# Stage 0 of a graph kernel rearranged: aggregation ahead of the z products, kv math and builds spread, two changes in VectorE's opening list

### Which function is being tuned?

```python
xn = _layernorm(x)                                     # 3125 x 256
agg = segment_sum(xn[src], dst, num_segments=3125)     # 103125 edges
h = relu(agg @ W_rel + b_rel + xn @ W_root)            # 512 wide
i, f, g, o = split(h @ W_ih.T + b_ih + b_hh, 4)
c = sigmoid(i) * tanh(g)
gnn = (sigmoid(o) * tanh(c)) @ W_fc + b_fc
# mix: per head of 32 columns, over all nodes
k, v = _ln(xn, kln), _ln(xn, vln)                      # scaled by 1 / (std + eps)
kv = einsum('nd,ne->de', k, v) / N
mix = xn @ kv + xn
x = x + gnn + mix
x = x + ffn(_layernorm(x))                             # 8 experts, top 2
```

### Which lines change?

Transposes and aggregation of stage 0 come in TensorE's list ahead of the z products; the first part of stage 0 hands them on. The low part of the transposed rows is made on VectorE between the third and fourth z chunk. The kv math is cut: its first part runs before the stages and signals kv_read, and three parts follow the cells of stage 0, with kv_ready awaited before fc. The first six builds of stage 0 leave the aggregation: one stands between the w_root and w_rel products, two behind w_rel, and of the others up to three a turn. In VectorE's opening list the low half of w_fc comes after the edge counting, and the scaling of the head sums goes to ScalarE. Tiles and semaphores are renamed and moved in memory (cut here).

```diff
--- before.py
+++ after.py
@@ -66,6 +66,7 @@
 RING = 4
 EARLY = 6
 LATE = [[[6], [7], []], [[8], [9], []], [[10], [11], []], [[12], [13], []]]
+LATE0 = [[[3], [4], [5]], [[6], [7], [8]], [[9], [10], [11]], [[12], [13], []]]
 COARSE = 275
 COLS = EDGES // TILE
 FEW = COLS // COARSE
@@ -136,6 +137,11 @@
 def rounds(tiles, its):
 
     return [it for it in its if it < tiles * ROUNDS // TPG]
+
+
+def late_of(g, turn, q):
+
+    return (LATE if g else LATE0)[turn][q]
 
 
 def ring_at(parity, it):
...
@@ -701,7 +712,7 @@
 
             pool.wait_ge(st_xn, 96)
             for c in range(5):
-                pool.wait_ge(head_sum, c + 1)
+                pool.wait_ge(head_mean, c + 1)
                 v = xs_chunk(c).rearrange("p b (h c) -> p (b h) c", c=HEADC)
                 g_.tensor_tensor(v, v, head[:, 0, c * 5 * HEADS:(c + 1) * 5 * HEADS].unsqueeze(
                     2).broadcast_to([P, 5 * HEADS, HEADC]), ALU.subtract).then_inc(head_dev, 1)
@@ -837,7 +848,17 @@
                               gen[b][:, :].rearrange("p (k n) -> p k n", k=HC),
                               ACT.Copy).then_inc(wih_hi, 1)
 
+            def mean(c):
+                act.wait_ge(head_sum, c + 1)
+                heads = slice(c * 5 * HEADS, (c + 1) * 5 * HEADS)
+                a_.activation(head[:, 0, heads], head[:, 2, heads], ACT.Copy,
+                              scale=1.0 / HEADC).then_inc(head_mean, 1)
+
+            mean(0)
+            mean(1)
             for c in range(5):
+                if c < 3:
+                    mean(c + 2)
                 for i in range(GATES * c // 5, GATES * (c + 1) // 5):
                     take_w(i)
                 square_chunk(c)
@@ -846,17 +867,32 @@
             a_.activation(head[:, 1, :], head[:, 2, :], ACT.Sqrt,
                           scale=1.0 / (HEADC - 1)).then_inc(head_std, 1)
 
-            def stage(s):
+            def take_xnT(s):
                 n = s.n
                 for k in range(KC):
                     u = Use(s, f"xnT{k}")
                     act.wait_ge(u.ready, u.turn)
                     a_.activation(xnT[0][:, k, 0:n], u.bank[:, 0:n], ACT.Copy).then_inc(xn_hi, 1)
-                for it in rounds(s.build_tiles, range(EARLY)):
-                    take_count(s.g + 1, 1 - s.parity, it)
+
+            def take_agg(s):
+                n = s.n
                 act.wait_ge(agg_ready, s.g + 1)
                 a_.activation(agg[0][:, 0, 0:n], ps_agg[0][:, 0:n], ACT.Copy)
                 a_.activation(agg[0][:, 1, 0:n], ps_agg[1][:, 0:n], ACT.Copy).then_inc(agg_hi, 1)
+
+            take_xnT(Stage(0, 0, 0, TPG, TPG, False))
+
+            def stage(s):
+                n = s.n
+                if s.g == 0:
+                    take_agg(s)
+                    for it in range(3):
+                        take_count(1, 1, it)
+                else:
+                    take_xnT(s)
+                    for it in rounds(s.build_tiles, range(EARLY)):
+                        take_count(s.g + 1, 1 - s.parity, it)
+                    take_agg(s)
                 for i in range(HC):
                     u = Use(s, f"h{i}")
                     act.wait_ge(u.ready, u.turn)
@@ -881,7 +917,7 @@
                         act.wait_ge(u.ready, u.turn)
                         a_.activation(gate[:, j % 2, q, 0:n], u.bank[:, 0:n], f,
                                       bias=bg[:, q * HC + j:q * HC + j + 1]).then_inc(u.free, 1)
-                        for it in rounds(s.build_tiles, LATE[j][q]):
+                        for it in rounds(s.build_tiles, late_of(s.g, j, q)):
                             take_count(s.g + 1, 1 - s.parity, it)
                     act.wait_ge(c_ready, s.g * HC + j + 1)
                     a_.activation(cell[:, j % 2, 1, 0:n], cell[:, j % 2, 0, 0:n],
@@ -982,7 +1018,20 @@
                                         start=it == 0 and q == 0,
                                         stop=it == SRC_BLOCKS - 1 and q == 1)
                 if it == SRC_BLOCKS - 1:
-                    ins.then_inc(agg_ready, 1)
+                    ins.then_inc(agg_ready if s.g else agg_early, 1)
+
+            def send_xnT(s):
+
+                pe.wait_ge(ld_rows[s.parity], (s.pair + 1) * 32)
+                for k in range(KC):
+                    u = Use(s, f"xnT{k}")
+                    if u.before:
+                        pe.wait_ge(u.free, u.before)
+                    for v in range(s.tiles):
+                        ins = t_.transpose(u.bank[:, v * TILE:(v + 1) * TILE],
+                                           xn_row[:, s.parity, v, k * P:(k + 1) * P],
+                                           ident[0:TILE, 0:TILE])
+                    ins.then_inc(u.ready, 1)
 
             send_tables(0)
             for it in range(ROUNDS):
@@ -1015,6 +1064,12 @@
             for b in range(BANKS):
                 pe.wait_ge(pro_free[b], len(PRO[b::BANKS]))
 
+            s0 = Stage(0, 0, 0, TPG, TPG, False)
+            send_xnT(s0)
+            pe.wait_ge(xnl_ready, 5)
+            pe.wait_ge(cnt_taken, ROUNDS + 2)
+            for it in range(SRC_BLOCKS):
+                aggregate(s0, it)
 
             for c in range(5):
                 pe.wait_ge(z_ready, c + 1)
...
@@ -1065,23 +1122,26 @@
 
             def stage(s):
                 n, ne = s.n, s.even
-
-                pe.wait_ge(ld_rows[s.parity], (s.pair + 1) * 32)
-                for k in range(KC):
-                    u = Use(s, f"xnT{k}")
-                    if not (isinstance(u.before, int) and u.before == 0):
-                        pe.wait_ge(u.free, u.before)
-                    for v in range(s.tiles):
-                        ins = t_.transpose(u.bank[:, v * TILE:(v + 1) * TILE],
-                                           xn_row[:, s.parity, v, k * P:(k + 1) * P],
-                                           ident[0:TILE, 0:TILE])
-                    ins.then_inc(u.ready, 1)
-
-                pe.wait_ge(cnt_taken, s.g * ROUNDS + (s.tiles * ROUNDS // TPG + 2))
-                if not (isinstance(s.g, int) and s.g == 0):
+                if s.g == 0:
+                    with pe.If(runs_pe > 0):
+
+                        pe.wait_ge(ld_extra, 16)
+                        for k in range(KC):
+                            for v in range(s.tiles):
+                                ins = t_.matmul(ps_agg[k][:, v * TILE:(v + 1) * TILE],
+                                                extra[:, v, k * P:(k + 1) * P],
+                                                ident[0:TILE, 0:TILE], start=v == 0,
+                                                stop=v == s.tiles - 1)
+                        ins.then_inc(agg_redone, 1)
+                        pe.wait_ge(agg_redone, 1)
+                    pe.wait_ge(agg_early, 1)
+                    pe.sem_inc(agg_ready, 1)
+                else:
+                    send_xnT(s)
+                    pe.wait_ge(cnt_taken, s.g * ROUNDS + (s.tiles * ROUNDS // TPG + 2))
                     pe.wait_ge(agg_lo, s.g)
                 early = rounds(s.build_tiles, range(EARLY))
-                for it in range(SRC_BLOCKS):
+                for it in range(SRC_BLOCKS if s.g else 0):
                     if it % 3 == 2 and 0 < it // 3 <= len(early):
                         build(s.g + 1, 1 - s.parity, it // 3 - 1)
                     if it == 1:
@@ -1097,8 +1157,8 @@
 
                 u = Use(s, "xnT1")
                 pe.wait_ge(u.free, u.turn)
-                if isinstance(s.g, int) and s.g == 0:
-                    pe.wait_ge(kv_ready, 1)
+                if s.g == 0:
+                    pe.wait_ge(kv_read, 1)
                 hs = [Use(s, f"h{i}") for i in range(HC)]
                 for i, u in enumerate(hs):
                     if not (isinstance(u.before, int) and u.before == 0):
@@ -1107,6 +1167,8 @@
                         mm3(nc, u.bank[:, 0:ne],
                             (w_root[0][:, k, i * P:(i + 1) * P], w_root[1][:, k, i * P:(i + 1) * P]),
                             (xnT[0][:, k, 0:ne], xnT[1][:, k, 0:ne]), k == 0, False)
+                if s.g == 0:
+                    build(1, 1, 0)
                 pe.wait_ge(agg_lo, s.g + 1)
                 for i, u in enumerate(hs):
                     for k in range(KC):
@@ -1115,6 +1177,9 @@
                                    w_rel[1][:, k, i * P:(i + 1) * P]),
                                   (agg[0][:, k, 0:ne], agg[1][:, k, 0:ne]), False, k == KC - 1)
                     ins.then_inc(u.ready, 1)
+                if s.g == 0:
+                    build(1, 1, 1)
+                    build(1, 1, 2)
 
                 def gates(j):
                     for q in range(3):
@@ -1155,6 +1220,8 @@
                 else:
                     pass_turn("rank")
 
+                if s.g == 0:
+                    pe.wait_ge(kv_ready, 1)
                 for v in range(s.tiles):
                     u = Use(s, f"fc{v}")
                     pe.wait_ge(u.free, u.before)
@@ -1371,24 +1438,22 @@
```

(141 more changed lines are left out.)

### What does the profiler show before the change?

The page is one execution under the profiler, slowest core; times in us unless marked ns, Lnnn a source line. Parts: engine busy times, 40 slices in busy tenths (PEclk is TensorE's granted clock), DMA queues, the critical chain, the costliest instruction groups (busy, mean ns, idle before and its releaser), DMA issues.

```text
span 1137.0 us, 24630 instructions
## 1 busy us (share of the span) xinstructions
PE 1013.5 (89%) x8618; PEld 973.6 (86%) x8619; DVE 683.2 (60%) x1798; ACT 527.7 (46%) x1259; POOL 307.2 (27%) x342
## 2 busy tenths in 40 slices
PE   1635899999999999999999999955999999999997
PEld 1325799999999999999999999955999999999997
DVE  6986656766566666656666664442555545555554
ACT  4622253443534344353434434323666566666664
POOL 5140000102020210202021010231636655637623
PEclk9956899999999999999999999967999999999999
DMA  8432001101010100101010110405474563664622
GB/s 258 122 111 65 2 1 28 29 20 47 1 47 2 47 23 26 47 1 47 1 47 15 34 33 6 140 23 183 107 193 99 125 191 78 149 164 102 154 35 37
DMA packets 66317, 80.75 MB, mean 71 GB/s; under 512 B 9335, under 2 KB 57825, under 8 KB 66109
## 3 DMA queue, kind: packets, MB, share of 16 engines
q1 hardware_dynamic: 40924, 48.87, 14.4%
q0 software_dynamic: 25312, 30.80, 12.3%
HBM read 58.16 MB, written 22.37 MB: 71 GB/s over the span
## 4 chain that ended last, share of the span: by engine, by line
PE 71%; DVE 10%; DMA 6%; issue 4%; POOL 4%; ACT 4%; SPq 1%; POOLq 0%; DVEq 0%; PEldq 0%; ACTq 0%
PE bank L264 16%; PE bank L266 15%; PE bank L265 15%; PE bank L979 10%; PE bank L969 9%; DMA x_blk<-rows_d 2%; ACT h L866 2%; DVE oh_k L1322 2%; PE bank L1024 1%; ACT hTh L869 1%; DVE oh_a L1322 1%; POOL w2l L1863 1%; POOL e_w2l L1863 1%; PE bank L1978 1%; POOL out L1880 1%
## 5 line engine op out<-in xcount | busy, mean ns | idle before, releaser
L264 PE MATMUL bank<-hTh,w_ihh 128*128 128x250 f32 (+1 forms) x624 | 187.3, 300 | 5.3 <-DVE hTl L1639 4.6
L2054 DVE TENSOR_TENSOR gTl<-bank,gTh 128x256 fp32r<-128x256 f32 x224 | 94.9, 424 | 144.0 <-ACT gTh L1952 144.0
L266 PE MATMUL bank<-hTh,w_ihl 128*128 128x250 f32 (+1 forms) x624 | 174.9, 280 | 0.0
L265 PE MATMUL bank<-hTl,w_ihh 128*128 128x250 f32 (+1 forms) x624 | 174.2, 279 | 0.0
L802 ACT ACTIVATE counts<-bank 128x450 f16<-128x450 f32 x175 | 95.5, 547 | 133.0 <-PE bank L969 126.9
L969 PE MATMUL bank<-oh_k,oh_a 125*128 125x225 f16 x1050 | 138.8, 269 | 16.5 <-DVE oh_k L1322 16.4
L979 PE MATMUL bank<-counts,xn 128*128 128x250 f16 (+1 forms) x1300 | 149.6, 267 | 2.4 <-issue 2.4
L1322 DVE TENSOR_TENSOR oh_k<-iota_row,k_tab 125x1356 f16<-125x1356 f16 x175 | 149.8, 856 | 0.0
L741 POOL DMA_INDIRECT rows_d<-rows,posu x50 | 64.6, 1292 | 312.5 <-DVE posu L1617 243.9
L1946 ACT ACTIVATE bank<-bank,colsT 128x256 f32<-128x256 f32 x224 | 100.1, 447 | 100.5 <-PE bank L266 80.5
L979 PEld LDWEIGHTS bank<-counts,xn 128*128 128x128 f16 x1300 | 123.1, 98 | 13.8 <-issue 2.7
(11 more groups left out here) (261 smaller groups left out, 2603.0 us busy)
## 6 DMA issues: line engine op xcount, KB each, us to landing
e_raw_e<-in_L_ffn_W SPq DMA_DIRECT2D x16, 512.0 KB, 6.9
raw_e<-in_L_ffn_W SPq DMA_DIRECT2D x16, 512.0 KB, 6.7
x_blk<-rows_d SPq DMA_DIRECT2D x29, 260.0 KB
w1h<-in_L_ffn_W POOLq DMA_DIRECT2D x4, 1024.0 KB, 9.6
w2h<-in_L_ffn_W POOLq DMA_DIRECT2D x4, 1024.0 KB, 11.9
raw<-in_L_gnn_W_ih SPq DMA_DIRECT2D x6, 512.0 KB, 3.8
e_w1h<-in_L_ffn_W POOLq DMA_DIRECT2D x3, 1024.0 KB, 9.5
e_w2h<-in_L_ffn_W POOLq DMA_DIRECT2D x3, 1024.0 KB, 12.6
```

The lines of the kernel that those rows point to most:

```text
L264: nc.tensor.matmul(out, lh, rh, start=start, stop=False)
L265: nc.tensor.matmul(out, lh, rl, start=False, stop=False)
L266: return nc.tensor.matmul(out, ll, rh, start=False, stop=stop)
L2054: v_.tensor_tensor(gT[1][:, m, :], g32[m % 2][:, 0:SLOTS], gT[0][:, m, :], ALU.subtract).then_inc(gl_ready, 1)
```

### How fast was the old version?

| | us |
|---|---|
| median of three runs | 1139.79 (1139.17 to 1139.85) |
| the profiled execution | 1138.59 |
| its span | 1137.0 |
| TensorE busy (matmul) | 1013.5 (89%) |
| VectorE busy | 683.2 (60%) |
| ScalarE busy | 527.7 (46%) |
| GpSimd busy | 307.2 (27%) |

### What was expected?

VectorE and its load chain bound the opening, TensorE from stage 0 on. Root products 18 us earlier, less 12 given back in stage 0, leaves 6: 1134.0 us, range 1128.0 to 1139.0; faster by over 0.2%: 0.78.

### What happened to the run time?

Faster: a run takes 0.65% less time than it did.

The changed kernel took 1133.40 us (median of 11 runs, 1132.06 to 1139.58) against 1139.85 us before (11 runs, 1138.24 to 1150.08). The ratio is 0.9935, 95% interval 0.9907 to 0.9964: 6.45 us less by the medians. Both medians lie in the lower group, that of before as its slowest run. By the medians of the groups the change gives 6.5 us in the lower and 10.0 in the upper. The trace of before is of the first kind and the trace of after (1138.72 us, span 1137.0) of the second, so their equal spans say nothing; their stages are compared instead.

What follows compares the result with a forecast made beforehand.

Steps and rivals of the forecast that it cites:

- The opening list gives 7 us: VectorE's opening: counting fills the 2.8 us w_fc wait, 4.4 us of scalings go to ScalarE; w transposes about 7 us earlier.
- The opening's gain is spent on the aggregation; the order carries what is won: Before stage 0: z waits some 9 us for the aggregation, ending near 113.3 against 113.9; root products come 18 us earlier.
- Builds moved into stage 0 cost 3.5 us, the cold start of the root products 2 us: Stage 0, TensorE: six builds formerly between aggregation steps come later, 6 x 0.59 = 3.5 us; root products start cold, 2 us.
- ScalarE takes counts 1 and 2 before the h tiles: 3.4 us of idle time: Stage 0: ScalarE takes these counts first and their builds stand behind all h products, about 3.4 us of new idle time.
- VectorE delays the last builds and kv: 3 us: Stage 0: VectorE has 14 one-hots, the cells and kv math in some 35 us, delaying last builds and kv about 3 us.
- A lead at the second stage reaches the end: Behind stage 0, unstated: the 6 us left after stage 0 were forecast as the whole gain, with no term for later loss.

Runs made afterwards that it cites:

- second set of runs: The changed kernel once more with no edit, beside the kernel before: 10 runs, 1131.67 to 1140.38 us, ratio 0.9936 (0.9903 to 0.9968).
- last trace of the changed kernel: The changed kernel run once more with no edit, for one more trace of its end: one run, 1133.52 us, span 1131.9.

### Why was the prediction right, and where it was not?

The kernel became faster by 6.45 us (1139.85 to 1133.40), forecast were 5.8 (1134.0), so time and direction held. That the size came out so close is partly luck: the times of either kernel fall into two groups, the median of before is the slowest of its six lower runs, and with one more run in the upper group it would have been 1145.7 us. Group by group the change gave 6.5 and 10.0 us here, 5.0 and 7.1 in a second set of runs. The main cause is the shorter opening: with the two changes in VectorE's opening list alone, the second stage began 5.0 us earlier and the run's two groups of times fell by 4.6 to 4.8 us; with the new order of TensorE's list, the cut kv math and the spread builds alone, the second stage began 2.2 us earlier and the groups fell by 1.1 to 1.7 us. Both together gave 8.4 us at the second stage in the first trace (8.6 and 6.2 in two repeats of the same kernel). The two parts are thus told apart to about 2 us, the spread of those repeats. Neither part alone is clear of noise in its median (ratios 0.9934 to 1.0007 and 0.9943 to 1.0021); that the opening carries most rests on the traces and on the groups, which agree.

- **The opening list gives 7 us.** Right that everything comes earlier, a little large, and the cost of the scalings was mostly a wait and not their work. Moving the edge counting into the wait for w_fc took 2.6 of its 2.8 us away, and the head sums ran back to back in 7.0 us where with the scalings between them they took 11.7. Of the five scalings before, the first ran while GpSimd was idle and took 0.18 us; the other four took 1.03 to 1.12 us, and each ended as GpSimd's running subtraction did (the first of these four ended at 70.36, and the subtraction of 2.34 us that GpSimd began at 67.97 at 70.31). So some 3.5 of their 4.4 us were a wait for GpSimd, and it did not wholly leave: a sum of 128 x 12 behind them, 171 ns before, took 1904 ns, since GpSimd's subtraction now ran beside it: VectorE began it at 70.12, and it ended at 72.02, as GpSimd's third block did (four blocks from 65.05 on took 9.25 us; 65.05 + 3 x 2.31 = 72.0). Measured were 5.9 us, at the transposes of W_ih that follow. The Trainium skill, page "SBUF — State Buffer", section "Who interferes with whom", says that a VectorE instruction with two inputs in SBUF contends with a GpSimd instruction that reads SBUF, and that the later one waits until the earlier ends; the trace agrees, with 1904 against 171 ns. By the same section of the Trainium skill a tensor_reduce never contends on this chip, and here it took 1.47 to 1.49 us in the kernel before, beside GpSimd or not.
- **The opening's gain is spent on the aggregation; the order carries what is won.** This step failed. As a row of times it held nearly: rows landed at 90.8 us (forecast 89), the aggregation ended at 103.7 (102.5), z at 114.9 (113.3), the root products began at 117.8 (118, before 136.1). The last of these held by luck: z ended 1.6 us late, and the gap in front of the root products was 1.4 us where 2.45 us for a branch had been reckoned. But the step read the share of each part from one sum. Left alone, the opening has nothing ahead of z to be spent on: z began 5.8 us earlier and everything behind it followed. And the order without the opening makes the aggregation wait until 97.3 us, as the rows come 5.5 us later. That the rows set this start was shown by loading them sooner: the transposes began 3.4 us earlier, and the root products 3.2 us.
- **Builds moved into stage 0 cost 3.5 us, the cold start of the root products 2 us.** Right for the builds, right in two of three traces for the cold start. Six builds at 0.6 us are 3.6. In the first trace of the changed kernel the root products took 0.21 us each until 121.3, at a granted clock of half, and 0.12 behind that. In one of its two repeats they took 0.12 from the start. From the first of them to builds 1 and 2 it took 7.8 us in the two traces with half clock and 6.3 in that one: 1.6 us in two traces, nothing in the third.
- **ScalarE takes counts 1 and 2 before the h tiles: 3.4 us of idle time.** Right, and too small. The h tiles began only when both builds and counts were through (127.47 us), TensorE waited 2.3 us for their low halves, and its clock then went to half from about 131 to 135 us. With those two counts taken behind the h tiles the clock stayed up there, and from the start of these builds to the second stage the kernel took 31.5 us instead of 35.7 to 37.7: 4.2 to 6.2 us where 3.4 had been reckoned, and the fall of the clock behind the wait had no term of its own. The four runs of that kernel had a median of 1126.39 us. This is the largest thing the change gave back.
- **VectorE delays the last builds and kv: 3 us.** This term failed: the cost did not appear. From the last gate (156.07) to the second stage (161.70) it took 5.6 us, as before (164.47 to 170.10), and from 135.8 us on the groups of gate products, each with a build, came every 2.0 us without a gap; only build 3 waited 0.2 to 0.6 us for its one-hot in the three traces. VectorE had time for the kv parts between the cells.
- **A lead at the second stage reaches the end.** Assumed without a word, and only partly so. In the trace of before the clock fell near 742 us, in two traces of the changed kernel near 725, in a third near 737. With the early fall the last stage took 44.0 us instead of 35.8, and a lead of 8.2 us was 0.05 us at its end. In which executions the clock falls early differs within one kernel, and the upper group of times, which goes with it, has 5 of 11 runs before the change and 3 of 11 after (13 of 25 and 6 of 10 in the second set). In the trace with the late fall the lead was 6.2 us at the second stage, 5.6 at the last aggregation, 4.5 at the scatter and 5.1 at the end of the span.

So the total was met by misses that went against each other. Of the 18.3, 16.6 and 17.7 us won at the root products in three traces (18 forecast), stage 0 gave back 9.9, 8.0 and 11.6 us (12 forecast): VectorE's 3 us did not appear, and the wait for the h tiles with the half clock behind it took up to 2.8 us more than reckoned. Where the clock falls early at the end, the lead over a run with the late fall is lost there.

### What carries over to other kernels?

When a change fills an engine's idle time and also shortens what that idle time waited for, count each part alone before giving either the credit: here the small one, a few lines in another engine's opening list, carried most. Before moving work into a gap, look at what that work itself waits for (the rows, 5.7 us), and at the order of the engine that empties the buffers behind it. A wait on a matrix engine can cost more than its length where the clock falls after it: here 2.3 us of waiting cost 4.2 to 6.2.

### What did the runs show of the hardware that was not expected?

- The granted clock went to half (1.2 of 2.4 GHz) at the end of the graph part while TensorE's matmul column read 4.00 of 4 us: in the last trace of the changed kernel from 737 us on, behind stretches of 3.94 and 4.00 us busy. In the 8 us ahead of a late fall no trace here has a gap of over 0.1 us in TensorE's matmuls; the early falls come within 2 us of a gap of 0.6 to 1.3 us. Why is open.
- From the first root product to the second stage the same program took 42.0, 43.9 and 45.6 us in three executions. In the one of 42.0 us the clock was at half once, from about 131 to 134 us; in that of 43.9 twice, for some 3 us each; in that of 45.6 twice, for some 3 and some 7 us. All three have the stretch after the wait for the h tiles, and the one trace without that wait has none.
- With two pairs of row loads of 250 KB each issued 1.4 us apart, the core's DMA engines moved some 110 GB/s, and one of these loads took 6.62 us to land.
